# Splitting each half tile's pair products around other TensorE work, in a recommendation model on one core

## The chip, the cores and the metric

The kernel runs on one core of one Trainium2 chip. The metric is the device time of one execution in microseconds (us); lower is better.

## The reference

A DLRM forward pass in float32 over 512 samples. 13 dense features go through a bottom network (13, 512, 256, 128, relu after each layer) to `dense_out`. 26 tables of 12,500 rows of 128 give one embedding row each per sample. The 27 feature vectors of a sample are multiplied with each other, and the 351 products above the diagonal are kept. With `dense_out` they are the 479 inputs of the top network (1024, 1024, 512, 256, 1, relu after each).

```python
dense_out = _mlp(dense, [bw0, bw1, bw2], [bb0, bb1, bb2])
sparse_embeds = emb_tables[jnp.arange(NUM_SPARSE)[None, :], sparse]
features = jnp.concatenate([dense_out[:, None, :], sparse_embeds], axis=1)
inter = jnp.einsum('bnd,bmd->bnm', features, features)
interacted = inter[:, _TRIU[0], _TRIU[1]]
concat = jnp.concatenate([dense_out, interacted], axis=-1)
out = _mlp(concat, [tw0, tw1, tw2, tw3, tw4], [tb0, tb1, tb2, tb3, tb4])
```

## The kernel before

The 512 samples are four tiles of 128, and each tile is two half tiles of 64 samples, so that there are eight half tiles, s = 0 to 7. One list, `ORDER`, made by `stages()`, holds all stages of the program as tuples. Each engine walks through the whole list and issues, in that order, what is its own. So the place of a stage that only TensorE (PE) knows matters to PE's program alone. Semaphores join the engines; nothing is planned at run time.

The stages that matter here:

- `("F", s, j)` (L436): PE transposes gathered embedding rows into a bank `psT`, and ScalarE (ACT), or for the last and smallest job j = 3 VectorE (DVE), copies them to `FT` (L613). GpSimd (POOL) issues the 104 gathers (L412).
- `("G", s, c)`, and for s = 1 `("GL", 1, c)` and `("GH", 1, c)` (L444 to L467): the pair products, 32 samples' worth in each chunk c = 0, 1. One sample is one small float32 matmul (26 stationary columns, 26 moving ones) whose output goes to one of four partition groups of `psG`. The trace shows each of them as two weight loads and two matmuls, so a chunk is 128 instructions, and both chunks, called a burst below, are 256. Only chunk 0 waits: for the copies of `FT` and for the bank. `g_full` is raised at the end of each chunk, and all who read the bank wait for that of chunk 1. GL and GH make the lower and the upper columns of s = 1. So there are nine bursts: bursts 1 to 9 are G of s = 0, GL and GH of s = 1, and G of s = 2 to 7.
- `("EL", s)` (L627), `("LM", s)`, `("EX", s, part)` (L642), `("X", s)` (L726, L728): DVE and ACT take the products out of `psG`, DMAs move the low rows to `X` (L358, L363), and DVE splits `X` into a high and a low part.
- `("M", k, layer, n, t0, t1)` (L469 to L496): the products of top layer `layer` of tile k, output half n, blocks t0 to t1. A block is three matmuls of 128x512 at L493. Layer 0 of tile k needs the split of both its half tiles (`x_split`, L480).
- `("Z", ...)` takes a finished half of a layer out of PSUM (L748), `("A", ...)` has PE transpose it (L515) and ACT apply relu (L820), `("L", ...)` makes its low part on DVE (L754).
- `("W", p, n)` (L555): in the early part PE multiplies the rounded weights by the identity, and DVE subtracts the result from the raw weights (L684). `("ZD", k, n)` (L565): three matmuls that prepare the dense part of layer 0 of a later tile.

Half tiles 2k + 2 and 2k + 3 are made while tile k goes through the top layers. For k = 0 to 2 the list has the burst of 2k + 2 in layer 1, and the burst of 2k + 3 close to the beginning of layer 2; then come the rest of `M(k, 2, 0, ...)` and, as first work of the next tile that needs the half tile, `M(k+1, 0, 0, 1, 4)`.

Of the kernel before, what the change touches and what calls it, by code (L numbers as in the profile page):

```python
# [75 lines left out]
def stages():  # L76

    def cast(*pieces):
        return [("C", p) for p in pieces]

    def w(*pieces):
        return [("W" if p < VIA_PSUM else "R", p, n) for p in pieces for n in range(2)]

    def gram(kind, s):
        return [(kind, s, c) for c in range(2)]

    def zd(k, n):
        return [("ZD", k, n)]

    order = [("BT",), ("B0", 0), ("B0", 1), ("B0", 2), ("B0", 3), ("B1", 0, 0, 2), *cast(0), *w(0), ("B1", 0, 2, 4),  # L90
             *cast(1, 2), *w(1), ("G2", 0), ("B1", 1, 0, 2), *w(2), *cast(3), ("B1", 1, 2, 4), *w(3),
             *cast(4), ("G2", 1), ("F", 0, 0), *w(4), ("B2", 0, 1), *cast(5), ("F", 0, 1), *w(5), ("B2", 1, 2), *cast(6), ("BD",),
             ("D0", 0), *w(6), ("F", 0, 2), ("DS",), *cast(7), *w(7), ("F", 0, 3), *cast(8), *w(8), *gram("G", 0),
             *cast(9, 10), ("EL", 0), ("F", 1, 0), ("EX", 0, 0), ("EX", 0, 1), *w(9), ("D0", 1), ("F", 1, 1),
             *w(10), *cast(11), *gram("GL", 1), ("EL", 1), *w(11), *zd(1, 0), ("F", 1, 2), *zd(2, 0), ("F", 1, 3),
             ("X", 0), *zd(1, 1), *gram("GH", 1), *cast(12), ("EX", 1, 0), ("EX", 1, 1), *zd(3, 0),
             ("M", 0, 0, 0, 0, 1), ("M", 0, 0, 1, 0, 1), ("X", 1), *zd(2, 1), *zd(3, 1), *cast(13)]
    for k in range(TILES):
        def m(layer, n, a, b):
            return [("M", k, layer, n, a, b)]  # L100

        def z(layer, n):
            return [("Z", k, layer, n)]

        def turn(layer, n):
            return [("A", k, layer, n)]

        def lo(layer, n):
            return [("L", k, layer, n)]

        def f(s, j):
            return [("F", 2 * k + 2 + s, j)] if more else []

        def d(s):
            return [("D0", 2 * k + 2 + s)] if more else []

        def g(kind, s):
            return gram(kind, 2 * k + 2 + s) if more else []

        def e(kind, s, *part):  # L120
            return [(kind, 2 * k + 2 + s, *part)] if more else []

        def before(*stages):
            return list(stages) if k > 0 else []

        more = k + 1 < TILES
        order += m(0, 0, 1, 4) + (f(0, 1) if k == 1 else []) + z(0, 0) + before(("A", k - 1, 2, 0), ("L", k - 1, 2, 0)) + m(0, 1, 1, 3)
        order += turn(0, 0) + m(0, 1, 3, 4) + lo(0, 0) + z(0, 1) + before(("M3", k - 1))
        if k == 0:
            order += f(0, 0) + f(0, 1) + w(12) + m(1, 0, 0, 2) + turn(0, 1) + cast(14) + lo(0, 1) + f(0, 2) + d(0) + w(13)  # L130
            order += m(1, 0, 2, 4) + cast(15) + f(0, 3) + w(14) + m(1, 1, 0, 1) + cast(16) + g("G", 0) + e("EL", 0)
            order += m(1, 1, 1, 4) + e("EX", 0, 0) + e("EX", 0, 1) + d(1) + w(15) + f(1, 0) + m(1, 0, 4, 7) + w(16)
            order += m(1, 0, 7, 8) + f(1, 1) + z(1, 0) + m(1, 1, 4, 6) + turn(1, 0) + lo(1, 0) + m(1, 1, 6, 8) + z(1, 1)
            order += f(1, 2) + m(2, 0, 0, 1) + turn(1, 1) + f(1, 3) + m(2, 0, 1, 2) + lo(1, 1) + g("G", 1) + e("X", 0)
            order += m(2, 0, 2, 8) + e("EL", 1) + e("LM", 1) + e("EX", 1, 0) + e("EX", 1, 1) + z(2, 0) + [("F", 4, 0)]
            order += e("X", 1)
        elif more:
            order += f(0, 2) + f(0, 3) + m(1, 0, 0, 2) + turn(0, 1) + lo(0, 1) + [("Y", k - 1)] + m(1, 0, 2, 4)
            order += g("G", 0) + e("EL", 0) + m(1, 1, 0, 4) + e("EX", 0, 0) + e("EX", 0, 1) + d(1) + f(1, 0) + f(1, 1)
            order += m(1, 0, 4, 8) + z(1, 0) + m(1, 1, 4, 6) + turn(1, 0) + e("X", 0) + lo(1, 0) + f(1, 2)  # L140
            order += m(1, 1, 6, 7) + f(1, 3) + m(1, 1, 7, 8) + z(1, 1) + g("G", 1) + m(2, 0, 0, 1) + e("EL", 1) + turn(1, 1)
            order += lo(1, 1) + e("LM", 1) + m(2, 0, 1, 4) + e("EX", 1, 0) + e("EX", 1, 1) + m(2, 0, 4, 8)
            order += ([("F", 2 * k + 4, 0), ("F", 2 * k + 4, 1)] if k + 2 < TILES else []) + e("X", 1) + z(2, 0)
        else:
            order += m(1, 0, 0, 2) + turn(0, 1) + lo(0, 1) + [("Y", k - 1)] + m(1, 0, 2, 4) + m(1, 1, 0, 1)
            order += m(1, 0, 4, 8) + z(1, 0) + m(1, 1, 1, 4) + turn(1, 0) + lo(1, 0) + m(1, 1, 4, 8) + z(1, 1)
            order += m(2, 0, 0, 3) + turn(1, 1) + lo(1, 1) + m(2, 0, 3, 4) + m(2, 1, 0, 4) + m(2, 0, 4, 8) + z(2, 0) + m(2, 1, 4, 6) + turn(2, 0) + m(2, 1, 6, 8)
            order += z(2, 1) + lo(2, 0) + [("M3", k)] + turn(2, 1) + [("MP", 0)] + [("MP", 1)] + lo(2, 1) + [("MP", 2), ("Y", k)]
        if more and k + 2 < TILES:
            order += [("D0", 2 * k + 4)]  # L150
    return order


ORDER = stages()
SHARED = [s[1] for s in ORDER if s[0] == "LM"]

# [730 lines left out]
```

## Time and profile before

| what | value |
|---|---|
| median of 3 runs | 180.17 us (177.65 to 180.34) |
| the profiled execution | 180.88 us |
| its span, first to last instruction | 178.8 us |
| PE matmul busy | 160.0 us, 89% of the span |
| DVE, ACT, POOL busy | 91.3, 74.9, 101.3 us |
| mean granted TensorE clock | 0.962 |

The span is what the profile covers; 2.1 us of the profiled execution's time lie around it. Rows of PE are matmuls, rows of PEld weight loads. The time in a merged row runs from the first start to the last end, and it covers several instructions when it says x and a number. Since matmuls are pipelined, one's row overlaps the next one's: what a matmul costs is the distance of its start from the next start.

### The profile page before, as it was taken

The numbers are of one execution on the slowest core, as the hardware profiler recorded it, in microseconds if no ns is written. First come the engines' busy times: TensorE is split into PE (matmuls) and PEld (weight loads), VectorE is DVE, ScalarE is ACT, GpSimd is POOL, SyncE is SP. The second block draws the span as 40 slices with busy tenths as digits, with TensorE's granted clock in tenths as the row PEclk, the third lists the DMA queues.
The fourth block names the chain that finished last, engine by engine and source line by source line (L and its number), as shares of the span: only waits on it lengthen the run. The fifth ranks groups of instructions, "written<-read, shape, count | busy, mean of one in ns | idle before, by whom it ended". The sixth has DMA issues, their size and how long they took to land.

```text
span 178.8 us, 4614 instructions
## 1 busy us (share of the span) xinstructions
PE 160.0 (89%) x1846; PEld 124.3 (70%) x1846; DVE 91.3 (51%) x233; ACT 74.9 (42%) x170; POOL 101.3 (57%) x112
## 2 busy tenths in 40 slices
PE   0899958399699899975999999999999999999994
PEld 0445625167578687764797787889778887888983
DVE  3324786955445779465153634735363564432322
ACT  2666585756423764425032632632263361111100
POOL 4777777777777777777777777777772000000000
PEclk9999999859879999999699999999999999999999
DMA  3999999933821222223222322322231000000000
GB/s 81 318 379 390 389 329 294 339 86 62 291 59 47 44 58 54 55 56 60 50 56 50 64 55 54 63 50 57 50 66 34 4 7 4 0 0 0 4 0 0
DMA packets 9554, 18.14 MB, mean 101 GB/s; under 512 B 3863, under 2 KB 5143, under 8 KB 9406
## 3 DMA queue, kind: packets, MB, share of 16 engines
q1 hardware_dynamic: 5840, 10.98, 17.5%
q0 software_dynamic: 3328, 6.82, 17.0%
q8 instruction: 15, 0.25, 0.6%
q10 hardware_dynamic: 366, 0.05, 0.2%
q14 instruction: 5, 0.04, 0.1%
HBM read 17.60 MB, written 0.00 MB: 98 GB/s over the span
## 4 chain that ended last, share of the span: by engine, by line
PE 73%; POOL 10%; issue 8%; DMA 5%; DVE 3%; DVEq 0%
PE psO L493 47%; POOL emb L412 10%; PE psG L464 7%; PE psT L441 5%; PE psT L515 5%; DMA emb<-in_tables,rows 4%; PE psT L504 3%; PE psT L565 3%; PE psT L555 1%; DVE X L642 1%; DMA sp_idx<-in_sparse 1%; DVE z L748 0%; PE psT L582 0%; DVE low L627 0%; DVE psT L766 0%
## 5 line engine op out<-in xcount | busy, mean ns | idle before, releaser
L412 POOL DMA_INDIRECT emb<-in_tables,rows x104 | 100.1, 963 | 33.0 <-issue 30.2
L493 PE MATMUL psO<-whi,hhi 128*128 128x512 f32 (+1 forms) x104 | 41.7, 401 | 0.0
L493 PE MATMUL psO<-whi,hlo 128*128 128x512 f32 (+1 forms) x104 | 39.0, 375 | 0.0
L493 PE MATMUL psO<-wlo,hhi 128*128 128x512 f32 (+1 forms) x104 | 38.9, 374 | 0.0
L820 ACT ACTIVATE hhi<-psT 128x512 fp32r<-128x512 f32 (+1 forms) x21 | 12.1, 578 | 46.2 <-PE psT L515 46.2
L754 DVE SCALAR_TENSOR_TENSOR hlo<-psT,hhi 128x512 fp32r<-128x512 f32 (+1 forms) x21 | 14.0, 666 | 23.8 <-ACT hhi L820 23.7
L493 PEld LDWEIGHTS psO<-whi,hlo 128*128 128x128 f32 x104 | 19.6, 188 | 3.7
L493 PEld LDWEIGHTS psO<-whi,hhi 128*128 128x128 f32 x104 | 19.6, 189 | 3.3 <-issue 0.3
L493 PEld LDWEIGHTS psO<-wlo,hhi 128*128 128x128 f32 x104 | 19.7, 189 | 2.5
L613 ACT COPY FT<-psT 128x512 f32<-128x512 f32 x24 | 14.6, 626 | 16.0 <-PE psT L441 15.9
L684 DVE TENSOR_TENSOR wlo<-raw,psT 128x512 fp32r<-128x512 f32 x24 | 15.3, 683 | 10.8 <-PE psT L555 10.7
L642 ACT COPY X<-psG 16x32 f32<-16x32 f32 (+4 forms) x80 | 15.6, 219 | 8.9 <-issue 4.9
L464 PE MATMUL psG<-FT 128*26 128x26 f32 (+2 forms) x1152 | 15.2, 190 | 4.6 <-issue 3.4
L464 PEld LDWEIGHTS psG<-FT 128*26 128x26 f32 (+1 forms) x1152 | 12.6, 103 | 9.5 <-issue 7.4
L441 PE MATMUL psT<-ident,emb 128*128 128x128 f32 x104 | 16.6, 279 | 2.7 <-DMA emb<-in_tables,rows 2.7
L791 ACT CAST whi<-raw 128x1024 fp32r<-128x1024 f32 x17 | 17.3, 1045 | 1.4 <-DMA raw<-in_tw 1.4
L642 DVE COPY X<-psG 16x32 f32<-16x32 f32 (+4 forms) x80 | 15.7, 215 | 3.7 <-PE psG L464 2.6
L441 PEld LDWEIGHTS psT<-ident,emb 128*128 128x128 f32 x104 | 12.8, 143 | 6.2 <-issue 2.5
L627 ACT COPY low<-psG 14x224 f32<-14x224 f32 x16 | 8.8, 550 | 18.6 <-PE psG L464 18.5
L748 DVE TENSOR_TENSOR z<-psO,wide 128x512 f32<-128x512 f32 (+1 forms) x13 | 8.5, 651 | 15.1 <-PE psO L493 13.7
L627 DVE COPY low<-psG 14x224 f32<-14x224 f32 x16 | 8.8, 548 | 10.4 <-PE psG L464 10.2
L555 PE MATMUL psT<-whi,ident_r 128*128 128x512 f32 x24 | 11.9, 572 | 2.1 <-ACT whi L791 2.0
(78 smaller groups left out, 178.1 us busy)
## 6 DMA issues: line engine op xcount, KB each, us to landing
raw<-in_tw SPq DMA_DIRECT2D x17, 512.0 KB, 9.9
emb<-in_tables,rows POOLq DMA_INDIRECT x104, 3.0
wide<-in_wide_row SPq DMA_DIRECT2D x1, 1024.0 KB, 4.7
b<-in_bw SPq DMA_DIRECT2D x1, 512.0 KB, 3.5
b<-in_bw SPq DMA_DIRECT2D x1, 128.0 KB, 3.5
X<-low SPq DMA_DIRECT2D x8, 10.5 KB
X<-low SPq DMA_DIRECT2D x8, 8.2 KB
X<-low SPq DMA_DIRECT2D x8, 6.0 KB
```

Of the source, the lines that this page charges most:

```text
L412: nc.gpsimd.indirect_dma_start(out=emb[:, n % RING, :], out_offset=None, in_=tables, in_offset=bass.IndirectOffsetOnAxis(ap=rows[:, n:n + ...
L441: last = nc.tensor.transpose(ps[:, P * i:P * i + P], emb[:, n % RING, :], ident[:, :])
L464: last = nc.tensor.matmul(psG[m % GBUFS][32 * q:32 * q + rows, NUM_SPARSE * g + js.start:NUM_SPARSE * g + js.stop], features[:, 0:rows], f ...
L493: last = nc.tensor.matmul(ps, a, b, start=(t == first_kt(k, layer) and i == 0), stop=(last_t and i == 2))
L555: nc.tensor.matmul(ps[:, :], ident_r[:, :], whi[layer][:, t, BANK * n:BANK * n + BANK], start=True, stop=True).then_inc(full, 1)
L613: copy(FT[:, :, slot:slot + w], psT[n % TBUFS][:, 0:SUB * w].rearrange("p (f b) -> p b f", f=w)).then_inc(t_put[n % TBUFS], 1)
L627: last = copy(low[:, :, b::4], pairs(m, b)[0:NLOW, 0:NLOW])
L642: last = copy(at, pairs(m, b)[0:r, j + t0:j + t1])
L684: nc.vector.tensor_tensor(wlo[layer][:, t, at], raw[layer][:, t, at], psT[T_JOB[s] % TBUFS][:, :], ALU.subtract).then_inc(w_lo_made, 1)
L754: nc.vector.scalar_tensor_tensor(out=hlo[layer][:, at, :].rearrange("p a b -> p (a b)"), in0=psT[bank][:, 0:P * (at.stop - at.start)], sca ...
L791: nc.scalar.copy(whi[layer][:, t, :], raw[layer][:, t, :]).then_inc(w_hi_made, 1)
L820: nc.scalar.activation(hhi[layer][:, at, :].rearrange("p a b -> p (a b)"), psT[bank][:, 0:P * (at.stop - at.start)], ACT.Relu).then_inc(h_ ...
```

## The change

In all nine bursts the second chunk no longer follows the first directly. The helper `gram` takes stages that are put between the two. The stages so placed stood right before the burst (`W(8)`, `W(10)`, `ZD(1,1)` for bursts 1 to 3) or right behind it (one block of M, three matmuls, for bursts 4 to 9). No stage is added or taken away. `cast(11)` is a stage of ACT, and `W(10)` one of PE and DVE, so that no engine but PE gets another order.

```diff
-    def gram(kind, s):
-        return [(kind, s, c) for c in range(2)]
+    def gram(kind, s, *between):
+
+        return [(kind, s, 0), *between, (kind, s, 1)]
...
-             ("D0", 0), *w(6), ("F", 0, 2), ("DS",), *cast(7), *w(7), ("F", 0, 3), *cast(8), *w(8), *gram("G", 0),
+             ("D0", 0), *w(6), ("F", 0, 2), ("DS",), *cast(7), *w(7), ("F", 0, 3), *cast(8), *gram("G", 0, *w(8)),
...
-             *w(10), *cast(11), *gram("GL", 1), ("EL", 1), *w(11), *zd(1, 0), ("F", 1, 2), *zd(2, 0), ("F", 1, 3),
-             ("X", 0), *zd(1, 1), *gram("GH", 1), *cast(12), ("EX", 1, 0), ("EX", 1, 1), *zd(3, 0),
+             *cast(11), *gram("GL", 1, *w(10)), ("EL", 1), *w(11), *zd(1, 0), ("F", 1, 2), *zd(2, 0), ("F", 1, 3),
+             ("X", 0), *gram("GH", 1, *zd(1, 1)), *cast(12), ("EX", 1, 0), ("EX", 1, 1), *zd(3, 0),
...
-        def g(kind, s):
-            return gram(kind, 2 * k + 2 + s) if more else []
+        def g(kind, s, *between):
+            return gram(kind, 2 * k + 2 + s, *between) if more else list(between)
...
-            order += m(1, 0, 2, 4) + cast(15) + f(0, 3) + w(14) + m(1, 1, 0, 1) + cast(16) + g("G", 0) + e("EL", 0)
-            order += m(1, 1, 1, 4) + e("EX", 0, 0) + e("EX", 0, 1) + d(1) + w(15) + f(1, 0) + m(1, 0, 4, 7) + w(16)
+            order += m(1, 0, 2, 4) + cast(15) + f(0, 3) + w(14) + m(1, 1, 0, 1) + cast(16) + g("G", 0, *m(1, 1, 1, 2)) + e("EL", 0)
+            order += m(1, 1, 2, 4) + e("EX", 0, 0) + e("EX", 0, 1) + d(1) + w(15) + f(1, 0) + m(1, 0, 4, 7) + w(16)
...
-            order += f(1, 2) + m(2, 0, 0, 1) + turn(1, 1) + f(1, 3) + m(2, 0, 1, 2) + lo(1, 1) + g("G", 1) + e("X", 0)
-            order += m(2, 0, 2, 8) + e("EL", 1) + e("LM", 1) + e("EX", 1, 0) + e("EX", 1, 1) + z(2, 0) + [("F", 4, 0)]
+            order += f(1, 2) + m(2, 0, 0, 1) + turn(1, 1) + f(1, 3) + m(2, 0, 1, 2) + lo(1, 1) + g("G", 1, *m(2, 0, 2, 3)) + e("X", 0)
+            order += m(2, 0, 3, 8) + e("EL", 1) + e("LM", 1) + e("EX", 1, 0) + e("EX", 1, 1) + z(2, 0) + [("F", 4, 0)]
...
-            order += g("G", 0) + e("EL", 0) + m(1, 1, 0, 4) + e("EX", 0, 0) + e("EX", 0, 1) + d(1) + f(1, 0) + f(1, 1)
+            order += g("G", 0, *m(1, 1, 0, 1)) + e("EL", 0) + m(1, 1, 1, 4) + e("EX", 0, 0) + e("EX", 0, 1) + d(1) + f(1, 0) + f(1, 1)
...
-            order += m(1, 1, 6, 7) + f(1, 3) + m(1, 1, 7, 8) + z(1, 1) + g("G", 1) + m(2, 0, 0, 1) + e("EL", 1) + turn(1, 1)
+            order += m(1, 1, 6, 7) + f(1, 3) + m(1, 1, 7, 8) + z(1, 1) + g("G", 1, *m(2, 0, 0, 1)) + e("EL", 1) + turn(1, 1)
```

## Rows read from the trace of the kernel before

**Rows 1.** The page, parts 1 and 3: busy time; DMA queue, packets, MB, share
```profile
PE 160.0 (89%) x1846; PEld 124.3 (70%) x1846; DVE 91.3 (51%) x233; ACT 74.9 (42%) x170; POOL 101.3 (57%) x112
...
q8 instruction: 15, 0.25, 0.6%
```

**Rows 2.** Timeline of PE, the bursts: start, us, engine, line, operation, count, idle before
```profile
28.64 1.84 PE L464 MATMUL psG<-FT 128*26 128x26 f32 x128 [0.31 <-DVE FT L613]
...
36.60 1.82 PE L464 MATMUL psG<-FT 128*15 128x14 f32 x128
...
42.90 1.83 PE L464 MATMUL psG<-FT 128*26 128x12 f32 x112
46.49 0.29 PE L464 MATMUL psG<-FT 128*26 128x12 f32 x16 [1.75 <-issue]
...
62.55 1.51 PE L464 MATMUL psG<-FT 128*26 128x26 f32 x128 [0.51 <-issue]
...
75.66 0.99 PE L464 MATMUL psG<-FT 128*26 128x26 f32 x92
77.80 0.50 PE L464 MATMUL psG<-FT 128*26 128x26 f32 x36 [1.15 <-issue]
...
97.53 2.06 PE L464 MATMUL psG<-FT 128*26 128x26 f32 x128
...
109.81 1.85 PE L464 MATMUL psG<-FT 128*26 128x26 f32 x128
...
141.08 1.29 PE L464 MATMUL psG<-FT 128*26 128x26 f32 x128
```

**Rows 3.** Timeline of PE, the matmuls around burst 9
```profile
140.76 0.40 PE L493 MATMUL psO<-whi,hlo 128*128 128x512 f32 x1
...
142.30 0.50 PE L493 MATMUL psO<-whi,hhi 128*128 128x512 f32 x1
142.64 0.39 PE L493 MATMUL psO<-wlo,hhi 128*128 128x512 f32 x1
142.87 0.39 PE L493 MATMUL psO<-whi,hlo 128*128 128x512 f32 x1
```

**Rows 4.** L464 by stretches of 0.2 us: PE busy (x), PEld busy (x), clock, DMA, GB/s
```profile
141.40:141.60 0.20, 0.20 (x45) 0.20 (x31) 1.00 0.00 0
...
98.40:98.60 0.20, 0.13 (x16) 0.04 (x4) 1.00 1.06 184
```

**Rows 5.** DMA queues in the stretch 44.2 to 45.2 us
```profile
q8 instruction: 1, 0.02, 6.0%
```

**Rows 6.** Timelines of PE, ACT and DVE in the early part
```profile
33.19 0.30 PE L441 MATMUL psT<-ident,emb 128*128 128x128 f32 x1 [1.66 <-DMA emb<-in_tables,rows]
...
35.90 0.62 ACT L613 COPY FT<-psT 128x512 f32<-128x512 f32 x1 [0.99 <-PE psT L441]
...
42.37 0.32 DVE L613 COPY FT<-psT 128x128 f32<-128x128 f32 x1 [1.14 <-issue]
```

**Rows 7.** Timelines of DVE and PE behind burst 5
```profile
84.36 0.29 DVE L726 CAST Xhi<-X 128x192 fp32r<-128x192 f32 x1 [0.91 <-ACT X L642]
...
85.15 0.63 PE L493 MATMUL psO<-whi,Xhi 128*128 128x512 f32 x1 [2.06 <-issue]
```

**Rows 8.** Timelines of DVE, PE and ACT behind bursts 7 and 9
```profile
117.79 0.36 DVE L728 TENSOR_TENSOR Xlo<-X,Xhi 128x192 fp32r<-128x192 f32 x1
...
118.41 0.48 PE L493 MATMUL psO<-whi,Xhi 128*128 128x512 f32 x1
...
143.74 0.60 ACT L820 ACTIVATE hhi<-psT 128x512 fp32r<-128x512 f32 x1 [0.19 <-PE psT L515]
...
148.04 0.36 DVE L728 TENSOR_TENSOR Xlo<-X,Xhi 128x192 fp32r<-128x192 f32 x1
...
148.50 0.47 PE L493 MATMUL psO<-whi,Xhi 128*128 128x512 f32 x1
```

**Rows 9.** Busy time from 47.8 to 51.1 us: PE, PEld, DVE, ACT, POOL, clock, DMA
```profile
47.80:51.10 3.30, 3.30 (x9) 2.60 (x8) 1.71 (x8) 2.56 (x8) 2.59 (x3) 0.50 0.49 138
```

## The prediction

> **What bounds the kernel now.** I read the page first: PE is busy 160.0 of 178.8 us, no other engine over 57% [rows 1]. So the end is set by how long PE's own list takes and by its few pauses. I then followed PE's timeline from burst to burst [rows 2]. The reader is to see three things there.
>
> First, nine bursts of the same 256 instructions take very different times: 1.29 us (burst 9), 1.51 (burst 4), 1.85 (burst 7), 2.06 (burst 6; burst 8 repeats it). Burst 9 has neither gathers nor any other DMA beside it, since POOL's last gather is over by then. By stretches of 0.2 us it goes through 45 matmuls in one, burst 6 through 16 in its worst, with DMA running beside it [rows 4]. A burst lives from hand to mouth: its matmuls are so short that each small holdup in the supply of instructions shows, while under a 128x512 matmul it would not. These holdups are 0.2 to 0.3 us each and make up the 0.2 to 0.8 us by which the others are longer than burst 9. The first 0.3 us of every burst are free of them, as if instructions had been collected ahead.
>
> Second, bursts 3 and 5 are broken by pauses of 1.75 and 1.15 us "for issue" [rows 2]. The queue for instructions carries 15 transfers of together 0.25 MB, 16 KB each [rows 1]. One of them lies at 44.2 to 45.2 us [rows 5], 1.3 us after burst 3 began (42.90), and the burst goes on 1.3 us after it ended (46.49). Burst 5 has the same order of events. I read: a block of instructions is asked for when PE's program passes a certain place, arrives some 3.5 us later, and a burst runs through what is left in less. The Trainium skill ("Runtime: NRT & Kernel Launch", Instruction fetch mechanics) says that the next 16 KiB block of 256 instructions is fetched while the current one runs and that crossing into it is mostly hidden. The size agrees (0.25 MB in 15 transfers); "mostly hidden" does not for two of the nine bursts. What would follow if these pauses were not the block's is rival B.
>
> Third, behind the second burst of each tile hangs a chain: DVE and ACT take the products out, DMAs move them, DVE splits X, and only then can PE begin layer 0 of the next tile. Behind burst 5 PE stands idle 2.06 us for it [rows 7]. Behind burst 7 the split ends at 117.79 + 0.36 = 118.15 and PE begins at 118.41: 0.26 us to spare. Behind burst 9 it ends at 148.04 + 0.36 = 148.40 and PE begins 0.10 us later, as an engine does that was waiting [rows 8].
>
> **What a split costs by itself.** PE changes between long matmuls and small ones twice more in each burst. Around burst 9: long matmuls start 0.23 us apart (142.64, 142.87), but the last before the burst is followed by the burst after 0.32 us (140.76 to 141.08), which is 0.09 more. Behind it, the first long one starts some 0.12 us after the last small one (its end at 142.37 less the 0.19 us that one lasts, 142.18), which is 0.11 more than a small one's 0.01 us, and the second follows after 0.34 instead of 0.23 (142.30, 142.64), 0.11 more [rows 2, 3]. One split adds all three: 0.31 us. Bounds: 0 if the 0.09 and 0.11 come from the waits at chunk 0 and from what a burst leaves queued; 0.45 if the half clock of the early part doubles half of it. I take 0.31, the undisturbed burst's own value. In exchange chunk 1 starts with instructions collected during the product, so it gets a holdup-free first 0.3 us. Of the 0.2 to 0.8 us of holdups about half should go: 0.1 to 0.4 us.
>
> **Bursts 1 and 2 (W(8), W(10)).** Today these products cover waits. Burst 1 starts at 28.64, when DVE's copy of F(0,3) is done, for which PE stood idle 0.31 us [rows 2]; with W(8) moved inside, it starts at the same time and ends about 0.8 (W(8)) + 0.3 - 0.3 later. PE then waits 1.66 us for a gather at 33.19 [rows 6], and that hides it; no POOL wait is near. DVE's list moves by 0.45 us, still before it is needed at 36.5. Burst 2 starts at 36.60, right behind ACT's copy 35.90 to 36.52 [rows 2, 6]. Again W(10) no longer lies under that wait: burst 2's end, W(11) and what follows come 0.86 + 0.31 - 0.25 = 0.9 us later. Some of it comes back, as less of the following work falls into the half clock there. I take 0.65, bounds 0.3 and 1.0.
>
> **Burst 3 (ZD(1,1)).** It starts behind DVE's copy 42.37 to 42.69 [rows 6]; ZD(1,1) covered this wait and now will not. Its pause ends when the block arrives, and that counts from the burst's beginning. So the three matmuls (0.7 us) slide from before the burst into the pause: 0, apart from what it inherits. Bounds -1.6 (rival B) and +0.3.
>
> **Burst 5 (M(0,2,0,2,3)).** The same: its end stays at 78.2 us, with a pause of about 1.15 - 1.0 = 0.15 to 0.4 us in it. The 0.7 us of product are then done earlier, but layer 0 of the next tile waits for X, whose chain counts from the burst's end and has ACT's copies last, not PE [rows 7]. PE's idle time there grows from 2.06 to 2.75. Sum: 0. This is where a visible gain would be swallowed.
>
> **Bursts 4, 6, 8** have nothing that waits soon. Burst 4: +0.31 - 0.2 = +0.1. Bursts 6 and 8, 0.77 us longer than burst 9: +0.31 - 0.46 = -0.15 each.
>
> **Burst 7.** Its end moves by 0.69 (three matmuls of 0.23) + 0.31 - 0.5 = +0.5, the chain behind it too, against 0.26 us to spare: +0.25. Where both halves of its holdups stay it is +0.75.
>
> **Burst 9** has no holdups to lose: its end moves by 0.69 + 0.31 - 0.02 = +0.98. ACT's relu in the chain no longer waits 0.19 us for PE [rows 8], so X comes 0.78 later, and PE already waits for it: +0.78. Bounds +0.3 and +1.0.
>
> **Sum.** 0.65 + 0 + 0.1 + 0 - 0.15 + 0.25 - 0.15 + 0.78 = +1.5 us. On the profiled execution's own time that is 180.88 + 1.5 = 182.4. It stands 0.7 above the median of the runs, 180.17; on that the forecast is 181.7.
>
> **Rivals.**
> A. Switching costs nothing: the 0.3 us belongs to the waits at chunk 0. For: chunk 1 has no wait. Against: behind the burst, where nothing waits, 0.22 of it stands. Then 0.31 goes for the seven bursts other than 3 and 5, -2.2: 180.17 - 0.7 = 179.5.
> B. The supply gets ahead: the product between the chunks gives the block time to arrive, as the block was asked for earlier than I think. Burst 3 then ends 1.6 us earlier, burst 5 0.4, and the nine long matmuls that run at half clock from 47.8 to 51.1 us (level 1.2 GHz, after 1.75 us of idle PE) [rows 9] may run at full, half of 3.3 us back. 1.5 - 1.6 - 0.4 - 1.65 = -2.1: 178.0. This is the case that the Trainium skill's rule above (crossing mostly hidden) would be nearer to. Against: burst 3's block moves only 1.3 us after the burst begins.
> C. X comes late in every tile. The place is the wait of M(k+1,0,0) for the split. If holdups don't shrink and burst 5's pause doesn't hide the product, bursts 5, 7 and 9 end 1.0 later each, less 0.26 to spare behind burst 7 and 0.2 of relu behind burst 9, +2.5; with 0.65 + 0.1 + 0.3 + 0.3 before: +3.8 and 184.0. It decides wherever a second burst ends more than 0.26 us later. For: PE waits behind bursts 5 and 9 already.
>
> **How the numbers follow.** Forecast 0.48, A 0.2, B 0.17, C 0.15. The runs of before lie 2.7 us apart, so some tenths are lost in that. About 2% is what a measurement of this kernel can tell from no change: faster needs less than 176.6, slower more than 183.8. B with luck gives 0.06 faster; C and an unlucky forecast 0.11 slower; 0.83 same. The range takes in B and C: 178.0 to 183.9.
>
> **What would show it.** Right: each burst in two parts with three long matmuls between; first long one after chunk 0 0.11 late and its second at 0.34; chunks of about 0.55 us without holdups; bursts 1 to 3 start at most 0.1 us earlier, relative to DVE's and ACT's copies; pauses in bursts 3 and 5 still ending some 3.5 us after the burst began; PE idle 2.6 to 2.8 us behind burst 5 and 0.5 to 0.9 behind burst 9. Wrong: long matmuls 0.23 apart across the seams (A), pauses in bursts 3 and 5 gone and the half clock behind burst 3 with them (B), PE idle behind burst 7 of over 0.6 (C).

## The result, and the profile after

The changed kernel takes 181.43 us (median of 20 runs, 179.8 to 183.72), the kernel before 180.23 (20 runs, 177.65 to 182.84). The ratio is 1.0115, 95% interval 1.0075 to 1.0155: about 2.1 us slower, 1.4 to 2.8. Some executions of either kernel fall into a slower state, and the ratio compares the others alone; so it is not the quotient of the two medians (1.0067). Forecast were +1.5 us and no difference beyond 2%.

The profiled execution has a span of 178.3 us, below the 178.8 of before. That is the clock, which differs from execution to execution: here PE runs at half clock in 25.8 to 32.6 and 36.0 to 42.9 us, where it also waits for gathers and copies, and not behind bursts 3 and 5. In the profile of before it does so at 34.1 to 40.9, 47.8 to 51.1 [rows 9] and 85.3 to 88.7 us. So I compare stretches that have the same clock, and use the paired ratios for totals.

The timeline of PE in the kernel after, the bursts (a line added at `gram` makes L464 L465):

```profile
28.29 0.96 PE L465 MATMUL psG<-FT 128*26 128x26 f32 x64 [1.01 <-issue]
...
36.57 1.32 PE L465 MATMUL psG<-FT 128*15 128x14 f32 x64 [0.77 <-ACT FT L614]
...
44.30 1.02 PE L465 MATMUL psG<-FT 128*26 128x12 f32 x64 [0.47 <-DVE FT L614]
...
46.15 0.58 PE L465 MATMUL psG<-FT 128*26 128x12 f32 x48
47.98 0.29 PE L465 MATMUL psG<-FT 128*26 128x12 f32 x16 [1.25 <-issue]
...
62.48 0.72 PE L465 MATMUL psG<-FT 128*26 128x26 f32 x64 [0.51 <-issue]
...
64.03 0.85 PE L465 MATMUL psG<-FT 128*26 128x26 f32 x64
...
76.02 0.89 PE L465 MATMUL psG<-FT 128*26 128x26 f32 x64
...
77.73 0.89 PE L465 MATMUL psG<-FT 128*26 128x26 f32 x64
...
96.32 0.73 PE L465 MATMUL psG<-FT 128*26 128x26 f32 x64
...
97.86 0.84 PE L465 MATMUL psG<-FT 128*26 128x26 f32 x64
...
108.25 0.73 PE L465 MATMUL psG<-FT 128*26 128x26 f32 x64
...
127.68 0.97 PE L465 MATMUL psG<-FT 128*26 128x26 f32 x64
```

These answer to [rows 2]. Bursts 1 to 3 now begin with an idle PE (1.01, 0.77, 0.47 us): the products that covered these waits lie inside the bursts. Burst 3 still has its pause, 1.25 us in place of 1.75, and goes on 3.7 us after it began. Burst 5 has none. Burst 6 is two chunks of 0.73 and 0.84 where it was one of 2.06: most holdups are gone.

The seams, from PE's timeline around burst 9, to be read against [rows 3]:

```profile
139.46 0.40 PE L494 MATMUL psO<-whi,hlo 128*128 128x512 f32 x1
139.78 0.73 PE L465 MATMUL psG<-FT 128*26 128x26 f32 x64
140.44 0.50 PE L494 MATMUL psO<-whi,hhi 128*128 128x512 f32 x1
140.78 0.40 PE L494 MATMUL psO<-wlo,hhi 128*128 128x512 f32 x1
141.01 0.40 PE L494 MATMUL psO<-whi,hlo 128*128 128x512 f32 x1
141.34 0.73 PE L465 MATMUL psG<-FT 128*26 128x26 f32 x64
```

Chunk 1 waits for nothing, and still begins 0.33 us after the long matmul before it, as chunk 0 does (0.32). Between the two chunks the long matmuls start 0.34 and 0.23 apart. The prices of the forecast are there at the new seam.

The waits behind the second bursts, from the timelines of PE and DVE, to be read against [rows 7, 8]:

```profile
85.47 0.47 PE L494 MATMUL psO<-whi,Xhi 128*128 128x512 f32 x1 [2.79 <-issue]
```

```profile
112.84 0.69 DVE L755 SCALAR_TENSOR_TENSOR hlo<-psT,hhi 128x512 fp32r<-128x512 f32 x1 [0.66 <-ACT hhi L821]
```

```profile
113.59 0.50 PE L494 MATMUL psO<-whi,hhi 128*128 128x512 f32 x1 [0.22 <-DVE hlo L755]
...
148.03 0.47 PE L494 MATMUL psO<-whi,Xhi 128*128 128x512 f32 x1 [0.37 <-issue]
```

Behind burst 5 PE is idle 2.79 us (2.06 before), behind burst 9 0.37. The wait of 0.22 us at 113.59 is one that the forecast did not have. Nor had it this one, ahead of the transposes of a finished half behind burst 4, where PE does not wait in the kernel before:

```profile
71.66 0.66 PE L516 MATMUL psT<-ident,z 128*128 128x128 f32 x4 [0.18 <-DVE z L749]
```

From the start of one tile's layer 0 (its first block of X) to that of the next, in us:

| stretch | before | after |
|---|---|---|
| tile 0 to 1 (bursts 4, 5) | 33.28 | 33.66 |
| tile 1 to 2 (bursts 6, 7) | 33.26, part at half clock | 31.80, full clock |
| tile 2 to 3 (bursts 8, 9) | 30.09 | 30.75 |

`s_early` below has the bursts 4 to 9 of the kernel before, and took 31.82 from tile 1 to 2 at full clock. So bursts 6 and 7 together cost next to nothing in the changed kernel.

### The profile page after: what moved, and what is told of

The parts are those of the page before. It is cut to its first block, busy times and chain, and to the rows that moved or that the text cites. A ratio compares the mean times of both kernels' runs of the same rounds, so it can differ in the third digit from the quotient of the medians.

```text
span 178.3 us, 4618 instructions
## 1 busy us (share of the span) xinstructions
PE 159.6 (89%) x1846; PEld 122.6 (69%) x1846; DVE 92.0 (52%) x233; ACT 74.9 (42%) x170; POOL 101.0 (57%) x112
## 4 chain that ended last, share of the span: by engine, by line
PE 70%; POOL 11%; issue 7%; DVE 5%; DMA 4%; ACT 1%; DVEq 0%; ACTq 0%
PE psO L494 45%; POOL emb L413 11%; PE psG L465 7%; PE psT L516 5%; PE psT L442 5%; DMA emb<-in_tables,rows 3%; PE psT L505 3%; PE psT L566 3%; PE psT L556 1%; DVE X L643 1%; DMA sp_idx<-in_sparse 1%; DVE wlo L692 1%; ACT low L628 1%; DVE hlo L755 0%; DVE z L749 0%
## 5 line engine op out<-in xcount | busy, mean ns | idle before, releaser
L494 PE MATMUL psO<-whi,hhi 128*128 128x512 f32 (+1 forms) x104 | 42.2, 406 | 0.2 <-DVE hlo L755 0.2
L465 PEld LDWEIGHTS psG<-FT 128*26 128x26 f32 (+1 forms) x1152 | 13.1, 107 | 12.1 <-issue 9.4
L465 PE MATMUL psG<-FT 128*26 128x26 f32 (+2 forms) x1152 | 15.6, 193 | 4.2 <-issue 2.8
L442 PE MATMUL psT<-ident,emb 128*128 128x128 f32 x104 | 17.3, 287 | 1.7 <-DMA emb<-in_tables,rows 1.7
L442 PEld LDWEIGHTS psT<-ident,emb 128*128 128x128 f32 x104 | 13.3, 147 | 5.2 <-DMA emb<-in_tables,rows 2.5
```

The source lines that it names most:

```text
L442: last = nc.tensor.transpose(ps[:, P * i:P * i + P], emb[:, n % RING, :], ident[:, :])
L465: last = nc.tensor.matmul(psG[m % GBUFS][32 * q:32 * q + rows, NUM_SPARSE * g + js.start:NUM_SPARSE * g + js.stop], features[:, 0:rows], f ...
L494: last = nc.tensor.matmul(ps, a, b, start=(t == first_kt(k, layer) and i == 0), stop=(last_t and i == 2))
```

## Experiments

### Parts of the change alone

`s_early` splits only bursts 1 to 3, `s_first` only the first burst of each tile (4, 6, 8), `s_second` only the second one (5, 7, 9). For `s_second`:

```diff
-            ... *cast(11), *gram("GL", 1, *w(10)), ...
+            ... *w(10), *cast(11), *gram("GL", 1), ...
-            ... + g("G", 0, *m(1, 1, 1, 2)) + e("EL", 0)
-            order += m(1, 1, 2, 4) + ...
+            ... + g("G", 0) + e("EL", 0)
+            order += m(1, 1, 1, 4) + ...
```

> Only bursts 1 to 3 are split (W(8), W(10), ZD(1,1)); the rest is as before. My sum: +0.65 us, bounds 0.3 to 1.0, ratio 1.002 to 1.006. PE's stage from layer 0 of tile 0 to layer 0 of tile 1 is as before, burst 5 with its pause of about 1.1 us included. Rival B (the supply gets ahead): -1.6 or better, and no pause in burst 3. Rival A (switching costs nothing): about +0.1.

Measured: 1.0047 (1.0011 to 1.0083), +0.8 us. The forecast's 0.65 holds; rival B's gain is excluded. Burst 3 keeps its pause of 1.25 us.

> Only the second burst of each tile is split (bursts 5, 7, 9). My sum: 0 + 0.25 + 0.78 = +1.0 us, ratio 1.004 to 1.008, with PE idle behind burst 5 grown from 2.06 to about 2.75 us and the time from layer 0 of tile 2 to layer 0 of tile 3 0.8 us longer. Rival C: +2.5 us, ratio 1.014. Rival A: +0.3 at most, as the switches are free and only X's lateness is left.

Measured: 1.0108 (1.0059 to 1.0157), +1.9 us (1.1 to 2.8), above the forecast's 1.0. Tile 0 to 1 takes 33.68 us (+0.40), tile 1 to 2 33.57 (+0.3, each with one stretch at half clock), tile 2 to 3 30.71 (+0.6). PE's timeline:

```profile
77.46 0.36 PE L465 MATMUL psG<-FT 128*26 128x26 f32 x24
78.13 0.52 PE L465 MATMUL psG<-FT 128*26 128x26 f32 x40 [0.31 <-issue]
...
85.71 0.77 PE L494 MATMUL psO<-whi,Xhi 128*128 128x512 f32 x1 [3.01 <-issue]
```

The pause of burst 5 is 0.31 us in place of 1.15, as the product slid into it, and PE's idle time behind it is 3.01. Most of what the product gained was given back there: from the start of burst 5 to tile 1 it takes 9.82 us, 9.49 before.

> Only the first burst of each tile is split (bursts 4, 6, 8). My sum: +0.1 - 0.15 - 0.15 = -0.2 us, ratio 0.997 to 1.001. Rival A: -0.3 each, -1.1 us in all, ratio 0.994. If holdups don't shrink: +0.9, ratio 1.005.

Measured: 1.0047 (1.0009 to 1.0085), +0.8 us: a miss of the forecast's -0.2. The bursts themselves did what they should: bursts 6 and 8 took 0.73 and 0.92, 0.73 and 0.73 us in their chunks. Tile 1 to 2 took 31.52 us, 0.3 less than in `s_early`. But tile 0 to 1 took 33.95 (+0.67), with PE waiting 0.34 us for DVE's `z` behind burst 4, a wait that the kernel before does not have. Tile 2 to 3 took 30.63 us, with PE idle 1.01 ahead of tile 3. PE's, DVE's and again PE's timeline:

```profile
71.39 0.66 PE L516 MATMUL psT<-ident,z 128*128 128x128 f32 x4 [0.34 <-DVE z L749]
```

```profile
146.56 0.29 DVE L727 CAST Xhi<-X 128x192 fp32r<-128x192 f32 x1 [1.68 <-DMA X<-low]
```

```profile
147.35 0.47 PE L494 MATMUL psO<-whi,Xhi 128*128 128x512 f32 x1 [1.01 <-issue]
```

Burst 9 is not split there, so its chain should be as before. The DMA of X's low rows ended it, where in the kernel before ACT's copies did: its last 8 packets came 0.6 us after the time, counted from burst 9's end, at which the last ones come in `s_early`, whose burst 9 is the same; and meanwhile a 16 KB instruction block for PE had been in transfer, until 0.01 us after the first of the late packets began. To test that:

`s_first_shift` adds 8 tiny matmuls ahead of F(7,0).

> s_first with 8 tiny matmuls (32 instructions) ahead of the transposes of F(7,0). In s_first the last 8 packets of X's low rows landed 0.6 us late behind burst 9, just when a 16 KB instruction block of PE was in transfer, and PE stood idle 1.0 us ahead of layer 0 of tile 3. If the block was in their way, asking for it 32 instructions earlier puts it ahead of them: idle 0.1 to 0.3 us, time from layer 0 of tile 2 to that of tile 3 some 0.6 us shorter than in s_first in spite of the fill. If the lateness comes from elsewhere, it stays at 1.0.

Measured: 1.0028 (0.9982 to 1.0073). The block did not move (it comes 3.6 us after burst 9's end in both), nor did the late packets (0.1 us earlier, again as the block's transfer ends). So nothing was told apart: that the two coincide is seen, that the one delays the other isn't shown. Instead the fill brought a pause into ordinary long matmuls:

```profile
143.31 0.39 PE L500 MATMUL psO<-wlo,hhi 128*128 128x512 f32 x1 [0.76 <-issue]
```

### Do late instruction blocks make the pauses?

`p_move` changes no work and no order of the kernel before. It lengthens PE's program at its very start, where PE waits for input:

```diff
+            def fill(ps, n):
+                for _ in range(n):
+                    nc.tensor.matmul(ps[0:26, 0:26], ident[:, 0:26], ident[:, 0:26], start=True, stop=True)
...
                     pe.wait_ge(ident_made, 2)
+                    fill(psT[0], 38)
                     pe.wait_ge(dense_step, 3)
```

> The kernel before with 38 tiny matmuls (152 instructions) at the very start of PE's program, where PE waits for the dense input: no work moves, only the place of each later instruction in the blocks of 256. If the pauses are late instruction blocks, the pauses in bursts 3 and 5 vanish and one of 1.3 to 1.9 us comes in burst 7, which begins some 215 instructions into a block. The time: burst 3 -1.6, burst 5 -1.1 (all of it on X's chain), burst 7 +1.7: about -1 us, ratio 0.99 to 1.0. If the pauses belong to what runs beside bursts 3 and 5 (the copies, the DMAs), they stay where they are.

PE's timeline in `p_move`, bursts 3, 5 and 7:

```profile
42.93 1.10 PE L468 MATMUL psG<-FT 128*26 128x12 f32 x69
44.47 0.33 PE L468 MATMUL psG<-FT 128*26 128x12 f32 x16 [0.44 <-issue]
45.21 1.19 PE L468 MATMUL psG<-FT 128*26 128x12 f32 x43 [0.41 <-issue]
...
73.83 1.51 PE L468 MATMUL psG<-FT 128*26 128x26 f32 x128
...
106.24 1.57 PE L468 MATMUL psG<-FT 128*26 128x26 f32 x117
109.94 0.29 PE L468 MATMUL psG<-FT 128*26 128x26 f32 x11 [2.14 <-issue]
```

Burst 5 went from 2.6 to 1.51 us, and burst 7, never broken before, has a pause of 2.14 us. 152 instructions that do nothing moved it there. That is the clearest result of the study. Burst 3 lost its 1.75 us, but two pauses of 0.4 came out in its place; what makes these stays open. `h_direct` below, whose PE program is that of the kernel before, has the same two and no long one:

```profile
43.92 0.35 PE L467 MATMUL psG<-FT 128*26 128x12 f32 x16 [0.42 <-issue]
44.68 1.12 PE L467 MATMUL psG<-FT 128*26 128x12 f32 x42 [0.40 <-issue]
```

So burst 3 is no evidence for the shift; bursts 5 and 7 are. The traces have a stronger one. I count all records of PE (matmuls, weight loads and the semaphore instructions between them) that start before a pause:

| pause | us | records before it | remainder of 256 |
|---|---|---|---|
| before and the changed kernel, burst 3 | 1.75, 1.25 | 961 | 193 |
| before and `h_direct`, burst 5 | 1.15, 1.44 | 1730 | 194 |
| `s_second`, burst 5 | 0.31 | 1729 | 193 |
| `p_move`, burst 7 | 2.14 | 2753 | 193 |
| `p_best`, burst 7 | 1.25 | 2754 | 194 |
| `s_first_shift`, long matmuls | 0.76 | 3521 | 193 |

All stand at the same place of a block of 256, while the two short pauses in burst 3 of `p_move` stand at 2 and 34. PE goes on 1.3 to 1.6 us after the block's transfer has ended. The place alone does not decide, though: most blocks are crossed without a pause. Burst 7 begins at the same place of the program, to one instruction, in `p_free`, `p_best` and `p_best2`, and only `p_best` has a long pause there. Its block's transfer ended 0.8 us after the burst began, that of `p_best2` 0.2 us before, that of `p_free` 4.3 before. So a pause needs a block that begins inside or right behind a burst, and a late transfer; what sets the time of the transfer stays open.

In time `p_move` is 1.0021 (0.9979 to 1.0063), against 1 us less expected: pauses were moved, not removed.

`p_free` fills 41 at the start and 13 ahead of F(5,0); `p_free_after` is the changed kernel with the same fill.

> The kernel before with 41 tiny matmuls at PE's start and 13 more ahead of the transposes of F(5,0), so that by the late-block theory no burst is placed where it can outrun its block. No pause of over 1 us in any burst; PE idle behind burst 5 about 2.06 us as before. Burst 5 ends 1.1 us earlier, which X's chain passes on; burst 3 gains little, as its other holdups of 0.6 us came out when the pause went; burst 7's fill costs 0.2. About -1.1 us, ratio 0.990 to 0.998. If blocks had nothing to do with it, the time is that of before plus 0.2 and the pauses stay.

> The changed kernel with the same fill. Against p_free it lacks the pauses that hid the product in bursts 3 and 5, so the split should cost more than it did: bursts 1 to 3 +0.65 to 1.3, burst 5 +0.9 (its end, and X's chain behind it), burst 7 +0.25, burst 9 +0.78, bursts 4, 6, 8 -0.2. About +2.6 us against p_free, so ratio 1.004 to 1.012 against before. If the split is what helps against late blocks (rival B), it costs no more here than it did without the fill, and the two filled kernels differ by 2 us or less.

Measured: `p_free` 1.0006 (0.9972 to 1.004), `p_free_after` 1.0223 (1.018 to 1.0266). No burst of `p_free` but burst 3 is broken, yet it gained nothing; the stretch from tile 1 to 2 grew by 1.0 us (34.23 against 33.26, each with one stretch at half clock). The second fill stands there and takes 0.8 us of it, four times what was expected of it:

```profile
101.30 0.87 PE L438 MATMUL psT<-ident 128*26 128x26 f32 x26
```

In these two kernels the split costs (1.0223 - 1.0006) x 180 = 3.9 us, against 2.1 without the fill. That is the direction of the forecast, against rival B: the pauses had hidden a part of the split's cost. The size is above the 2.6 expected. In the profiles the stretches between tiles grew by 0.59, 0.19 and 1.12 us, and tile 0's layer 0 begins 1.1 later. In this early part PE waits long ahead of burst 2:

```profile
38.61 0.71 PE L471 MATMUL psG<-FT 128*15 128x14 f32 x64 [2.84 <-DVE FT L717]
```

DVE works from burst 1's end without a pause through its copies and W(9) to the copy of the dense column, for which burst 2 waits; the forecast took this chain as not limiting. But burst 1 ends 2.8 us later than in `p_free`, and 1.8 of that stood before any split (it starts at 30.28, against 28.52). How much of the early part is the split's stays open.

### What makes the holdups?

```diff
             for n in range(SUBS * PAIRS):
...
+                if n >= 4 * PAIRS:
+                    pool.dma_start(emb[:, n % RING, :], tables[P * n:P * n + P, :]).then_inc(gathered[n % RING], 16)
+                    continue
                 nc.gpsimd.indirect_dma_start(
```

> The kernel before, but the gathers of half tiles 4 to 7 are plain DMAs of 128 rows in place of indirect ones, so these half tiles compute with other rows of the tables. If the holdups of 0.2 to 0.3 us inside a burst come from the indirect gathers that GpSimd prepares, bursts 6, 7 and 8 take 1.2 to 1.3 us like burst 9, in place of 1.85 to 2.06, and the time falls by 1 to 1.7 us. If they come from any DMA traffic or from the pair products' place, they stay at 1.7 us or more.

PE's timeline in `h_direct`, bursts 5 to 8:

```profile
74.73 0.97 PE L467 MATMUL psG<-FT 128*26 128x26 f32 x92
77.14 0.50 PE L467 MATMUL psG<-FT 128*26 128x26 f32 x36 [1.44 <-issue]
...
95.32 1.34 PE L467 MATMUL psG<-FT 128*26 128x26 f32 x128
...
106.89 1.29 PE L467 MATMUL psG<-FT 128*26 128x26 f32 x128
...
125.33 1.29 PE L467 MATMUL psG<-FT 128*26 128x26 f32 x128
```

Bursts 6 to 8 take 1.29 to 1.34 us instead of 1.85 to 2.06, all like burst 9 [rows 2], with as many bytes moved in all. During burst 7 POOL issues plain DMAs without a break and they move 133 GB/s, more than the 69 beside the same burst before; beside burst 6 70 GB/s are left, beside burst 8 none. So the holdups belong to the indirect gathers. Their times say the same: in the kernel before there are eight of 0.17 to 0.28 us in bursts 6 to 8, and each begins either 0.06 to 0.09 us before a gather on POOL starts or 0.36 to 0.37 us after. The ratio is 0.9846 (0.9795 to 0.9896; four executions), 2.8 us, more than the bursts alone (2.0); where the rest lies stays open.

> The changed kernel with the gathers of half tiles 4 to 7 as plain DMAs, so these half tiles compute with other rows of the tables. Without holdups in bursts 6 to 8 the split has nothing to give back there: each costs 0.29 us, as burst 9 does, and burst 7 delays X by 0.98 like burst 9. Against h_direct (ratio 0.985) about +3.3 us, so ratio 1.000 to 1.006 against before. If the relief from holdups was worth nothing in the changed kernel, the difference stays at 2.1 us, ratio 0.996.

Measured: 1.0106 (1.0063 to 1.0149), so 4.6 us above `h_direct`. The holdups' relief was worth something: without it the split costs 4.6 us (some 1.2 either way) against 2.1. Again the direction holds and the size is above the expected 3.3. A part may be the clock: in its profile PE runs at half clock behind burst 5, which costs 1.6 us there, and in that of `h_direct` it does not.

### What does one cut cost?

`q_four`: bursts in four chunks, `g("G", 0, *m(1, 1, 0, 1), *m(1, 1, 1, 2), *m(1, 1, 2, 3))` for 4, 6 and 8, no cut elsewhere.

> Only bursts 4, 6 and 8 are split, but into four quarters with one block (three long matmuls) between each two: three cuts each in place of one. If a cut costs 0.31 us for its switches, the three bursts cost 9 x 0.31 = 2.8 us of switches, less some 1.3 us of holdups that no longer show: +1.5 us, ratio 1.006 to 1.011. If switching costs nothing (rival A), it is 1.3 us faster, ratio 0.993.

Measured: 1.0103 (1.0043 to 1.0164; four executions), +1.9 us; rival A's 0.993 is excluded. PE's timeline, burst 6:

```profile
96.95 0.41 PE L467 MATMUL psG<-FT 128*26 128x26 f32 x32
98.19 0.41 PE L467 MATMUL psG<-FT 128*26 128x26 f32 x32
99.44 0.41 PE L467 MATMUL psG<-FT 128*26 128x26 f32 x32
100.67 0.41 PE L467 MATMUL psG<-FT 128*26 128x26 f32 x32
```

Each quarter starts 1.24 us after the last: 0.23 us of its own, three long matmuls of 0.23 (0.69), and 0.32 for switching. There is no holdup in any quarter of the three bursts. Burst 5 of this run is not split and yet has no pause (75.40 to 77.13 us): its block landed at 67.5, 8 us before the burst, where it lands at 76.3 in the kernel before. The forecast had no reason for such a shift, and none was tested.

### A version that is faster than both

> As p_free, but the 13 tiny matmuls stand ahead of the transposes of F(4,0), where PE waits some 2 us for X anyway. In p_free they stood in front of F(5,0), where PE has no slack, and the stretch from layer 0 of tile 1 to burst 7 was about 1 us longer than before. Expected: no pause in any burst, that 1 us back, about -0.8 us against before, ratio 0.993 to 0.999. If p_free lost its time elsewhere, it stays at 1.0.

> p_best, and in tile 0 F(3,3) moves ahead of the first block of layer 2 and the second block behind burst 5, so that burst 5 begins 0.7 us earlier. PE waits over 2 us for X behind burst 5, and X counts from the burst's end: the stretch from layer 0 of tile 0 to that of tile 1 should fall by 0.7 us, and the idle time by the same. Against before about -1.5 us, ratio 0.989 to 0.996. If the DMAs of X's low rows or GpSimd's traffic set that wait, it gains nothing over p_best.

```diff
-            order += f(1, 2) + m(2, 0, 0, 1) + turn(1, 1) + f(1, 3) + m(2, 0, 1, 2) + lo(1, 1) + g("G", 1) + e("X", 0)
-            order += m(2, 0, 2, 8) + ...
+            order += f(1, 2) + f(1, 3) + m(2, 0, 0, 1) + turn(1, 1) + lo(1, 1) + g("G", 1) + e("X", 0)
+            order += m(2, 0, 1, 8) + ...
```

Measured: `p_best` 0.9981 (0.995 to 1.0012), no faster than before within its interval; `p_best2` 0.9945 (0.9919 to 0.9971), which is 1.0 us below the kernel before and some 3 below the changed one. PE's timeline in `p_best` and then in `p_best2`:

```profile
108.29 0.55 PE L470 MATMUL psG<-FT 128*26 128x26 f32 x42 [1.25 <-issue]
```

```profile
73.45 1.82 PE L470 MATMUL psG<-FT 128*26 128x26 f32 x128
...
82.40 0.47 PE L499 MATMUL psO<-whi,Xhi 128*128 128x512 f32 x1 [0.76 <-issue]
```

`p_best` still met a pause in burst 7, against its expectation. `p_best2` has none, and PE's idle time ahead of tile 1 fell from 1.44 to 0.76 us, as expected. But tile 0 to 1 takes 33.33 us against 33.45, so the expected 0.7 us did not arrive there: F(3,3), now earlier, waits 0.95 us for its gather, against 0.45. Its gain over `p_best` is rather tile 1 to 2 (32.15 against 33.28), whose order is the same in both. 0.7 us of it lie between bursts 6 and 7, where `p_best` stands idle at the transposes of gathered rows, and the rest behind, where it has the pause. So which part of the 1.0 us is the edit's and which is where blocks and gathers happened to fall is not shown.

## Why the prediction was right, and where not

What each split of a tile costs can be read from PE's timeline: from the start of its burst to the start of the next burst, or of the next tile's layer 0. The block that moved into the burst lies in this stretch in both kernels. The start of burst 8 before is

```profile
128.81 2.06 PE L464 MATMUL psG<-FT 128*26 128x26 f32 x128
```

and `s_early`, whose code is that of before in all these stretches, shows how much they differ between two executions. All stretches are at full clock.

| burst, to | forecast | before | `s_early` | after | after less before |
|---|---|---|---|---|---|
| 4, to 5 | +0.1 | 13.11 | 13.13 | 13.54 | +0.43 |
| 5, to tile 1 | 0 | 9.49 | 9.42 | 9.45 | -0.04 |
| 6, to 7 | -0.15 | 12.28 | 12.10 | 11.93 | -0.35 |
| 7, to tile 2 | +0.25 | 8.60 | 8.88 | 9.02 | +0.42 |
| 8, to 9 | -0.15 | 12.27 | 12.11 | 12.10 | -0.17 |
| 9, to tile 3 | +0.78 | 7.42 | 7.42 | 8.25 | +0.83 |

- **Switches, 0.31 us a split:** right. 0.33 us ahead of chunk 1, 0.34 behind its first long matmul, and 0.32 in each cut of `q_four`. Rival A falls.
- **Holdups, about half gone:** right in kind, shown by `h_direct` to come from the indirect gathers. In bursts 6 and 8 alone they pay for the switches. One reading of [rows 4] was wrong: the 45 are all matmuls that overlap the 0.2 us, and 24 began in it. No term of the sum used it.
- **Pauses from late blocks:** shown by `p_move` and by the count of instructions ahead of each pause. The forecast that the product slides into the pauses without gaining anything holds in bursts 3 and 5; burst 3 went on 3.7 us after its start (3.5 forecast). For burst 5 the 3.5 never held: it went on 2.1 us after its start before [rows 2] and 2.2 in `s_second`. For the Trainium skill's rule ("Runtime: NRT & Kernel Launch", Instruction fetch mechanics), that crossing a 16 KiB block is mostly hidden, the trace agrees for most blocks and not for all: of those in the kernel before, two cost a pause, of 1.75 and 1.15 us, and one in `p_move` 2.14. The same section gives PE room for 2048 instructions, eight such blocks. With so much asked for ahead, 152 instructions more at the start would not have moved a pause; here they did, and in the trace of before each block's transfer begins when PE is at most some 260 instructions ahead of its place.
- **Bursts 1 to 3, +0.65:** right within its interval (+0.8).
- **Burst 4, +0.1:** mis-sized, the largest miss. +0.43 here and +0.73 in `s_first`. That nothing waits soon behind burst 4 was wrong: DVE takes its products out later, is then later with `z`, and PE waits 0.18 us for it at 71.66 (0.34 in `s_first`). 0.2 more lie in the burst itself, 0.1 above the forecast.
- **Burst 5, 0:** right in the changed kernel (-0.04): the pause is gone, and PE's idle time behind it grew by 0.73 us, about as much as the product that moved. In `s_second` it is +0.33. The 0.38 us more of tile 0 to 1 come from burst 4.
- **Burst 6, -0.15:** -0.35 measured, but `s_early` already has 0.18 less than before.
- **Burst 7, +0.25:** the mechanism named was X, and X was not it: its split is done 0.42 us before PE begins layer 0, where 0.26 us were to spare before. What PE met is another wait: ACT applies relu for M(1,2,0) behind the copies of the low rows, as the burst and the product in front of relu have changed places, and PE waits 0.22 us for `hlo` at 113.59. That the size is near is luck.
- **Bursts 8 and 9, -0.15 and +0.78:** -0.17 and +0.83 measured; the idle time of 0.37 is below the 0.5 to 0.9 forecast.
- **Bursts 4, 6, 8 alone, -0.2:** not confirmed. `s_first` is +0.8 us (0.2 to 1.5). In its profile burst 4 costs 0.7, bursts 6 and 8 give back 0.2 and 0.45, and burst 9, which is not split, takes 1.0 us longer, with the late low rows of X. In the whole change these are not late.
- **The sum:** +1.5 against +2.1 (1.4 to 2.8). The six stretches add up to +1.1 and `s_early` gives +0.8, together 1.9. Of the 0.4 to 0.6 us above the forecast, burst 4 has 0.3, and burst 7 and the early part some 0.15 each, while burst 6 gave back 0.2 more. The three parts measured alone add up to 3.5, of which 1.0 are the late rows of `s_first`; each is known to about 0.7 us, so this doesn't settle how they add. The upper end of the range, 183.9, lay 0.1 below rival C's 184.0, which it was to take in.

## What to carry to other kernels

Cutting a burst of small matmuls to give its instructions time costs two changes of matmul shape (0.3 us here), and pays only where more holdups than that are hidden; where a burst's end starts a chain that somebody waits for, work placed inside it is work placed ahead of the chain. Moves of work into a pause gain nothing when the pause's end is fixed and the next wait counts from it. And before a reordering of an engine with dense instruction streams is judged by one pause more or less, count the instructions ahead of each pause, in several runs: pauses that share a remainder of 256 point to late instruction blocks. Shifting the program by some instructions that do nothing tests it, but look at a run with the same program too, as pauses also come and go without a shift.

## What was not expected

- 152 idle instructions moved a pause of 2.14 us into burst 7; in `s_first_shift`, with 32 of them, a pause of 0.76 us came into a row of ordinary 128x512 matmuls.
- An indirect gather on GpSimd holds up TensorE's small matmuls by 0.2 to 0.3 us, though they share no data at that moment: 1.29 us for 256 instructions without them, up to 2.06 with them. Plain DMAs of the same size did not, of which burst 7 of `h_direct` is the one case.
- The first 0.3 us of every chunk in bursts 4 to 9 are free of them; in the split kernels the earliest stands 0.38 us behind a chunk's start. So quarters of 0.23 us are never hit, though in each of the twelve a gather starts within 0.35 us of the quarter's start.
